# Folding the eight partial sums of a tile by a tree of three additions, for all tiles

### Which function is being tuned?

```python
fields = [39, 128, 128, 128]
x0 = xk = x                                  # (512, 39, 16), f32
for idx, s in enumerate([128, 128, 128]):
    w = weights[idx].reshape(39, fields[idx], s)
    out = jnp.einsum('bid,bjd,ijs->bsd', x0, xk, w) + biases[idx][None, :, None]
    outs.append(out)
    xk = out
y = jnp.sum(jnp.concatenate(outs[1:], axis=1), axis=-1)
```

### What does the change do?

The list of the tiles whose fold is a tree of three additions is widened from tiles 6 and 7 to all eight.

```diff
-TREE = [NT - 2, NT - 1]
+TREE = list(range(NT))
```

### What did one profiled run look like?

How to read it: one execution, slowest core, us unless ns; L and a number is a source line. 1 busy time by engine, 2 the same in 40 slices (tenths; PEclk the granted TensorE clock), 3 DMA queues, 4 the chain that set the end, 5 groups by cost and what they waited for, 6 DMA issues and landing times.

```text
span 93.8 us, 1728 instructions; the slowest of 8 cores (92.5 to 93.8 us)
## 1 busy us (share of the span) xinstructions
PE 85.4 (91%) x506; PEld 67.1 (72%) x506; DVE 70.7 (75%) x187; ACT 62.4 (67%) x212; POOL 59.2 (63%) x57
## 2 busy tenths in 40 slices
PE   6997499999996999799999999999999999999860
PEld 2496389866873688488788888888887888767550
DVE  0355158999999953999999509999799963999532
ACT  2700278799809699659569937979997999960120
POOL 6020454964784999959984999991884695383000
PEclk9999966999999999999999999999999999999999
DMA  2999999999962999992000000000000000000010
GB/s 43 286 195 250 304 342 319 316 319 351 310 229 54 301 195 312 286 390 82 0 0 3 7 0 0 0 0 0 3 3 0 0 0 7 0 0 0 0 28 7
DMA packets 4829, 11.59 MB, mean 124 GB/s; under 512 B 827, under 2 KB 1444, under 8 KB 4820
## 3 DMA queue, kind: packets, MB, share of 16 engines
q1 hardware_dynamic: 4532, 10.96, 38.3%
q10 hardware_dynamic: 288, 0.52, 1.9%
HBM read 11.42 MB, written 0.07 MB: 122 GB/s over the span
## 4 chain that ended last, share of the span: by engine, by line
PE 52%; DVE 19%; POOL 9%; DMA 8%; issue 6%; ACT 1%; SPq 1%; DVEq 0%; POOLq 0%
DMA prod<-in_w0pq 8%; DVE slots L598 8%; PE banks L662 7%; PE banks L663 7%; PE banks L666 7%; PE bankh L687 6%; PE bankv L662 6%; POOL slots L653 6%; PE bankv L663 5%; PE bankv L666 5%; PE bankg L702 4%; DVE z L352 3%; PE bankv L712 3%; DVE wl L319 3%; DVE h L540 2%
## 5 line engine op out<-in xcount | busy, mean ns | idle before, releaser
L484 ACT ACTIVATE prod<-banks,xc 128x128 f32<-128x128 f32 x180 | 49.8, 394 | 9.3 <-PE banks L666 9.1
L653 POOL TENSOR_TENSOR slots<-slots,prod 128x512 f32<-128x512 f32 x23 | 30.3, 1322 | 5.2 <-ACT prod L484 3.2
L598 DVE SCALAR_TENSOR_TENSOR slots<-bankv,xc,slots 128x128 f32<-128x128 f32 x100 | 27.1, 338 | 0.4 <-PE bankv L666 0.4
L662 PE MATMUL banks<-wh,h0h 128*128 128x512 f32 (+1 forms) x47 | 21.8, 465 | 0.2 <-DVE wl L319 0.2
L663 PE MATMUL banks<-wl,h0h 128*128 128x512 f32 (+1 forms) x47 | 18.4, 392 | 0.0
L666 PE MATMUL banks<-wh,h0l 128*128 128x512 f32 (+1 forms) x47 | 18.4, 391 | 0.0
L540 DVE TENSOR_REDUCE h<-slots 128x128 f32<-128x1024 f32 x6 | 12.0, 1998 | 5.8 <-POOL slots L653 5.8
L649 POOL TENSOR_TENSOR slots<-prod 128x512 f32<-128x512 f32 x8 | 10.5, 1312 | 8.3 <-ACT prod L484 8.2
L687 PE MATMUL bankh<-z,w0s 128*128 128x256 f32 (+2 forms) x50 | 13.6, 358 | 2.3 <-POOL w0s L326 2.1
L662 PE MATMUL bankv<-wh,h0h 128*128 128x512 f32 x33 | 14.7, 446 | 0.9 <-DVE wl L319 0.9
L663 PE MATMUL bankv<-wl,h0h 128*128 128x512 f32 x33 | 13.1, 397 | 0.0
(11 more groups left out here) (64 smaller groups left out, 88.1 us busy)
## 6 DMA issues: line engine op xcount, KB each, us to landing
wf<-in_w SPq DMA_DIRECT2D x4, 512.0 KB, 9.9
w2s<-in_w SPq DMA_DIRECT2D x4, 512.0 KB, 10.6
x<-in_xz SPq DMA_DIRECT2D x3, 512.0 KB, 9.4
xblk<-in_xblocks SPq DMA_DIRECT2D x4, 320.0 KB, 14.5
x<-in_xz SPq DMA_DIRECT2D x3, 384.0 KB, 11.2
x<-in_xz SPq DMA_DIRECT2D x3, 256.0 KB, 12.1
prod<-in_w0pq ACTq DMA_DIRECT2D x2, 256.0 KB, 4.4
w2s<-in_w SPq DMA_DIRECT2D x1, 448.0 KB, 8.7
```

The lines of the kernel that those rows point to most:

```text
L484: a = nc.scalar.activation(to[:, lane], banks[S_AT[t, k] % RING][:, lane], ACT.Copy, scale=xc[:, t, i:i + 1])
L598: nc.vector.scalar_tensor_tensor(out=part, in0=bankv[v % RING][:, m * S:(m + 1) * S], scalar=xc[:, t, i:i + 1], in1=part if n else seed, o ...
L653: nc.gpsimd.tensor_tensor(sums, sums, second, ALU.add).then_inc(s_q, 1)
L662: nc.tensor.matmul(o, ah, bh, start=start, stop=False)
```

### How long did it take before?

| | before |
|---|---|
| median of 3 runs | 95.75 us (95.33 to 96.71) |
| the profiled execution | 95.59 us, span of its slowest core 93.8 us |
| spans of the 8 cores | 92.5 to 93.8 us, granted clock 0.982 to 1.000 |
| busy: PE, PEld | 85.4 us (91%), 67.1 us (72%) |
| busy: DVE, ACT, POOL | 70.7 us (75%), 62.4 us (67%), 59.2 us (63%) |

### What was predicted before the run?

TensorE, gapless from about 40 to 84 us, was taken to bound the kernel, folds costing only where it waits or PSUM banks aren't free. 95.75 + 1.6 + 0.6 - 0.2 = 97.75 us; predicted 97.7, range 95.8 to 99.4 us.

### Did it help?

The edit cost 4.2% of the run time.

| | before | trees in all tiles |
|---|---|---|
| median of 4 runs | 95.91 us (95.33 to 96.71) | 99.78 us (98.87 to 99.93) |
| ratio, 95% interval | | 1.0419 [1.0364, 1.0474] |
| profiled execution, span of its slowest core | 95.59, 93.8 us | 99.93, 98.1 us |
| spans of the 8 cores | 92.5 to 93.8 us | 95.3 to 98.1 us |
| busy PE, DVE, POOL | 85.4, 70.7, 59.2 us | 86.5, 73.3, 61.8 us |

A forecast was written before the change was run, and what follows sets the result against it.

The forecast's parts named there:

- The additions stand beside GpSimd: Folds beside busy GpSimd: each of three additions waits until a GpSimd instruction ends; tile 0's fold ends near 40.3, not 38.75 us.
- the prediction's way to 95.2 us: Strongest opposing case: additions slip between GpSimd's instructions at nearly 1.4 us, TensorE's 0.53 us wait goes; no separate chance given.
- Tile 0: 1.6 us more on TensorE's path: Fold of tile 0, beside busy GpSimd: its later end adds 1.6 us of TensorE waiting on the path.
- Tiles 1 to 3: 0.6 us: Folds of tiles 1 to 3 also meet GpSimd; matmuls have more slack, VectorE full from 40 to 48 us: 0.6 us.
- Tiles 4 and 5 save 0.5 us each, off the path: Folds of tiles 4 and 5 meet an idle GpSimd and save 0.5 us each, off the path.
- 0.2 us taken up elsewhere: TensorE's waits: some 0.2 us of them may be taken up elsewhere, subtracted from the sum.

### Why the direction was right and the size was not

The change made the kernel 4.2% slower, 99.78 against 95.91 us. The main cause, worth 3.0 us: an addition of VectorE with both operands in SBUF stands (makes no progress) while GpSimd's instruction beside it runs, and the strided sum over one operand does not. A fold by three additions waits out up to three GpSimd instructions: 3.35 us for tile 0 where the strided sum took 1.98 us. With GpSimd's instructions cut to 16 columns, and ScalarE and the DMA as they were, the three additions took 686, 425 and 292 ns in all tiles; in the changed kernel their means are 814, 701 and 707 ns. VectorE's instruction with one operand in PSUM and one in SBUF took 338 ns in both kernels and 340 ns with GpSimd's instructions cut, so it is not stretched. The Trainium skill, "SBUF — State Buffer", section "Who interferes with whom", states this rule: a VectorE instruction with two SBUF inputs contends with a GpSimd instruction that reads SBUF, through a port pair that is an exclusive lock, while `tensor_reduce` on trn2 does not contend. The traces agree; in the kernel before, the strided sums took 1.97 to 2.02 us, beside a busy GpSimd (tiles 0 to 3) and beside an idle one (tiles 4 and 5).

Point by point:

- **The additions stand beside GpSimd.** Foreseen from one subtraction that took 1.78 us instead of 0.67. It held in detail: the additions of tile 0's fold end 0.54, 0.29 and 0.15 us after the GpSimd instruction at their side, and did not slip in at their undisturbed lengths, the prediction's way to 95.2 us. The 0.54, 0.29 and 0.15 us are about what 512, 256 and 128 columns need (an estimate: an undisturbed addition takes 131 ns more for 256 columns than for 128, and 268 ns more for 512 than for 256).
- **Tile 0: 1.6 us more on TensorE's path.** Right, and 0.2 us too much. TensorE's wait for the fold grew from 0.53 us to 1.90 us, 1.4 us more.
- **Tiles 1 to 3: 0.6 us.** This is the term that failed. On seven of eight cores the stretch from tile 0's fold to the end grew by 3.0 us (57.0 to 60.0; on the eighth the clock fell too), so with 1.4 us at tile 0 these tiles cost 1.6 us. The prediction named PSUM banks that come free late as a possible path, but sized the term by the slack of the matmuls that need the folded tile and by VectorE's full stretch from 40 to 48 us. The loss came behind that, near 62 us: VectorE empties its next bank only behind the fold of tile 3, which went from 2.02 to 3.38 us, and TensorE stood idle for 1.43 us until that bank was free. With tile 0 strided and the rest trees, the stretch was 58.7 us on the five cores at full clock: 1.7 us of the loss remain without tile 0. With only tile 3 strided the wait for the bank was gone.
- **Tiles 4 and 5 save 0.5 us each, off the path.** Right. GpSimd is idle there and the fold takes 1.5 us; with trees in tiles 4 to 7 alone the time was the same as before, ratio 1.001 [0.9956, 1.0063].
- **0.2 us taken up elsewhere.** It did not come: TensorE's two waits grew by 2.8 us together, and the stretch by 3.0 us.
- **The clock.** Missing from the sum. The loss of 3.0 us behind the start of tile 0's fold is 3.1% of 95.91 us and gives 98.9 us, which is inside the range of 95.8 to 99.4 us; the measured ratio is 4.2%, about 1.0 us more, and this last part takes the time out of the range. In the profiled execution one core of eight kept its TensorE waiting for 3.81 us at tile 0, had a granted clock of 0.50 from 38 to 45 us, and needed 62.6 us instead of 60.0. With only tile 3 put back to the strided sum, the profiled execution, the longest of four, had a fall behind a wait of 1.9 us on seven cores of eight, and each lost 1.3 us against the eighth. Six matmuls put ahead of that wait cut it to 0.6 us: no core of the profile had a fall behind it, and the ratio was 1.0313 [1.0244, 1.0381]. In the four executions of the changed kernel the slowest core had a mean clock of 0.961 to 0.983, with the six matmuls 1.000 in three of four. So a share of the clock is likely, and not shown. The Trainium skill, "TensorE: Matmul & The Clock Gate", section "HAM oscillation — how this bites in real kernels", describes TensorE coming back at the lower clock after a wait for a DMA; here traces show the same, a granted clock of 0.50, after a wait for VectorE.

What stays open: how much of that last 1.0 us in the time is the fall of the clock. The two ratios, 1.0419 [1.0364, 1.0474] for the changed kernel and 1.0313 [1.0244, 1.0381] with the six matmuls, nearly exclude each other, but not quite. And the profiled execution of the changed kernel argues against it: its slowest core had no fall behind the wait. Of the 4.3 us between the two profiled spans, 3.0 us lie behind the start of tile 0's fold and 1.3 us ahead of it; the core was late already at the start of that fold (38.06 us, against 36.77 us at the latest before), in code that the change does not touch, with its clock at 0.50 from 10 to 17 us.

### What carries over to other kernels?

An instruction's duration is only good beside the neighbour that it was measured with: before replacing a one-operand reduction on VectorE by two-operand additions, look at what GpSimd does at each place where it will run, and count one of GpSimd's instructions for every dependent addition. When an instruction on a second engine gets longer, follow not only who needs its result but also what that engine frees late behind it, PSUM banks first. And where TensorE was without gaps, a new wait can cost more than its own length, since the clock may fall behind it (here 1.3 us behind a wait of 1.9 us, on some cores).

### What did the hardware show that was not expected?

A wait of TensorE was followed by the lower clock on some cores and not on others, in the same program. Over the kernels with GpSimd's full work, counting each core's wait at tile 0: of 33 cores with a wait of 1.11 us or less none had a fall behind it; of 13 cores with 1.86 to 1.92 us seven had one; the two cores with 2.37 and 3.81 us both had one. All seven come from one execution, that with only tile 3 strided. The cost behind the wait was 1.3 us after 1.9 us of waiting and 2.6 us after 3.81 us.

Stretches at a granted clock of about 0.8 came in six of the eight profiled executions and always on both of two neighbouring cores (0 and 1, 2 and 3, 4 and 5, 6 and 7), also ahead of the changed code; where they lay in TensorE's gapless part they cost up to 2.0 us (56.7 against 54.7 us with short GpSimd instructions and trees). Nothing here tells what starts them.
